# Rounding steps of two quantisations and masked attention keys moved from VectorE to ScalarE in a two-layer transformer kernel

### What does this kernel compute?

```python
def _act_quant(x):
    scale = QB / jnp.clip(jnp.max(jnp.abs(x), axis=-1, keepdims=True), 1e-05, None)   # QB = 127
    q = jnp.clip(jnp.round(x * scale), -QB - 1, QB) / scale
    return x + jax.lax.stop_gradient(q - x)
...
normed = _layernorm(hidden_states, ln_w, ln_b)      # hidden_states: a mix of the 32 rows of each sample
q, k, v = _bitlinear(normed, Wq), _bitlinear(normed, Wk), _bitlinear(normed, Wv)   # 32, 8 and 8 heads of 16
q, k = _rope(q), _rope(k)
attn = softmax(q @ k.T * scale)                     # within a sample, a key head serves 4 query heads
x = x + _bitlinear((attn @ v), Wo)
x = x + ffn(mix(x))                                 # 16 gated experts of 56, the best 2 of them weighted
```

### What was edited?

The multiplication that rounds, once per quantisation and tile, becomes an activation on ScalarE (`round1`, `round2`), and the clamp a step of its own on VectorE behind it (`clip1`, `clip2`). The factor 1/127 is folded into the operation on the peak, so the later multiplication by 127 goes, and the scaling of the weights' factors by 1/127 goes as well; the reciprocal now comes ahead of the factors for dequantising. The masked keys (`km1`), one VectorE operation of 1024 columns, become 8 activations of 128 columns on ScalarE, ahead of the copy of the transposed queries (`qT1`). TensorE's list and its filler matmuls stay as they are.

```diff
-        weight.23 gs.1:1 xqT:0 weight.24 weight.25 weight.26 qT1:0 soft1.0:0 v1:0 weight.27 xqT:1 soft1.1:0 pT1.0:0
-        wide1:0 pT1.1:0 sum1:0 weight.28 weight.29 weight.30 qT1:1 weight.31 weight.32 weight.33 v1:1 oqT:0 soft1.0:1
-        soft1.1:1 pT1.0:1 weight.34 pT1.1:1 wide1:1 zs:0 weight.35 sum1:1 choose:0 oqT:1 silu.0:0 zs:1 weight.36
-        weight.37 weight.38 choose:1 weight.39 silu.1:0 weight.40 es.0:0 silu.0:1 es.1:0 weight.41 es.0:1 silu.1:1
-        es.1:1""",
+        weight.23 gs.1:1 round1:0 xqT:0 weight.24 weight.25 weight.26 km1:0 qT1:0 soft1.0:0 v1:0 weight.27 round1:1
+        xqT:1 soft1.1:0 pT1.0:0 wide1:0 pT1.1:0 sum1:0 weight.28 weight.29 weight.30 km1:1 qT1:1 weight.31 weight.32
+        round2:0 weight.33 v1:1 oqT:0 soft1.0:1 soft1.1:1 pT1.0:1 weight.34 pT1.1:1 wide1:1 zs:0 weight.35 sum1:1
+        round2:1 choose:0 oqT:1 silu.0:0 zs:1 weight.36 weight.37 weight.38 choose:1 weight.39 silu.1:0 weight.40
+        es.0:0 silu.0:1 es.1:0 weight.41 es.0:1 silu.1:1 es.1:1""",
...
-        gs.1:1 norm1:0 quant1:0 norm0:1 rope:0 km1:0 norm1:1 soft1.0:0 quant1:1 soft1.1:0 vb1:0 sum1:0 rope:1 o1:0
-        km1:1 quant2:0 soft1.0:1 soft1.1:1 x3:0 sum1:1 vb1:1 zs:0 o1:1 quant2:1 choose:0 silu.0:0 x3:1 zs:1 choose:1
+        gs.1:1 norm1:0 quant1:0 clip1:0 norm0:1 rope:0 norm1:1 soft1.0:0 quant1:1 clip1:1 soft1.1:0 vb1:0 sum1:0 rope:1 o1:0
+        quant2:0 clip2:0 soft1.0:1 soft1.1:1 x3:0 sum1:1 vb1:1 zs:0 o1:1 quant2:1 clip2:1 choose:0 silu.0:0 x3:1 zs:1 choose:1
...
+            elif name in ("round1", "round2"):
+                which = name[-1]
+                after(act, S, "scale" + which, i)
+                w = bank("mix1" if which == "1" else "turno", i)
+                a.activation(w, w, ACT.Identity, scale=small[:, i, 17:18], bias=magic[:, 0:1])\
+                    .then_inc(S["round" + which], 1)
...
+            elif name == "km1":
+                after(act, S, "turnk", i)
+                for g in range(KV):
+                    last = copy(km1[:, i, :].rearrange("p (b g k) -> p b g k", b=BT, g=KV)[:, :, g, :],
+                                bank("turnk", i)[:, 0:P].rearrange("p (b k) -> p b k", b=BT),
+                                scale=p4[:, P4["kmask"]][:, g:g + 1])
+                last.then_inc(S["km1"], 1)
...
             v.reciprocal(wscale[:, :], dequant[:, :]).then_inc(S["scales_made"], 1)
-            dve.wait_ge(S["scales_made"], 1)
-            v.tensor_scalar(dequant[:, :], dequant[:, :], 1.0 / QB, None, ALU.mult)
...
-        def quantize(src, i, which):
+        def peaks(src, i, which):
 
             peak, scale = small[:, i, 16:17], small[:, i, 17:18]
             done(v.tensor_reduce(peak, src, AX_X, ALU.max, apply_absolute_value=True))
-            done(v.tensor_scalar(peak, peak, 1e-5, None, ALU.max))
+            done(v.tensor_scalar(peak, peak, 1e-5, 1.0 / QB, ALU.max, ALU.mult))
+            v.reciprocal(scale, peak).then_inc(S["scale" + which], 1)
             r = (0, 3) if which == "1" else (3, 4)
             v.tensor_scalar(small[:, i, 12 + r[0]:12 + r[1]], dequant[:, r[0]:r[1]], peak, None, ALU.mult)\
                 .then_inc(S["absmax" + which], 1)
-            done(v.reciprocal(scale, peak))
-            done(v.tensor_scalar(scale, scale, QB, None, ALU.mult))
-            done(v.tensor_scalar(src, src, scale, MAGIC, ALU.mult, ALU.add))
-            v.tensor_scalar(xq[:, i, :], src, -MAGIC, QB, ALU.add, ALU.min).then_inc(S["xq" + which], 1)
...
             elif name == "quant1":
-                quantize(bank("mix1", i), i, "1")
+                peaks(bank("mix1", i), i, "1")
+            elif name in ("clip1", "clip2"):
+                which = name[-1]
+                after(dve, S, "round" + which, i)
+                v.tensor_scalar(xq[:, i, :], bank("mix1" if which == "1" else "turno", i), -MAGIC, QB, ALU.add, ALU.min)\
+                    .then_inc(S["xq" + which], 1)
...
-            elif name == "km1":
-
-                after(dve, S, "turnk", i)
-                v.tensor_tensor(km1[:, i, :].rearrange("p (b g k) -> p b g k", b=BT, g=KV),
-                                bank("turnk", i)[:, 0:P].rearrange("p (b k) -> p b k", b=BT).unsqueeze(2)
-                                .broadcast_to([P, BT, KV, C]),
-                                p4[:, P4["kmask"]].unsqueeze(1).unsqueeze(3).broadcast_to([P, BT, KV, C]), ALU.mult)\
-                    .then_inc(S["km1"], 1)
```

More of the change, by code:

```diff
@@ L191 @@
 val0 o0 out0 x1 x1b conv hp hturn hs_high hs_low latgate gsum up f sq turnf fs_high fs_low turns gs_high
-gs_low down var0 rstd0 x2 mix1 var1 rstd1 absmax1 xq1 turnx xqT q1 kv1
+gs_low down var0 rstd0 x2 mix1 var1 rstd1 absmax1 scale1 round1 scale2 round2 xq1 turnx xqT q1 kv1
 roped_q roped v1 added added_k vrep1 vb1 turnk km1 turnq qT1 score1 below1 exp1 turnp1 pT1 val1 sum1 o1
@@ L819, in _ @@
                 after(dve, S, "turno", i)
-                quantize(bank("turno", i), i, "2")
+                peaks(bank("turno", i), i, "2")
             elif name == "x3":
```

### What did one profiled run look like?

One profiled execution on the slowest core, in us unless ns is written; L12 is line 12 of the kernel. 1 busy time (PEld: TensorE's weight loads), 2 busy tenths in 40 slices (PEclk: granted clock), 3 DMA queues, 4 the chain that ended last, 5 costly groups with the idle time before them and its releaser, 6 DMA issues.

```text
span 153.3 us, 2310 instructions; the slowest of 8 cores (149.1 to 153.3 us)
## 1 busy us (share of the span) xinstructions
PE 146.7 (96%) x838; PEld 114.8 (75%) x842; DVE 98.6 (64%) x211; ACT 66.1 (43%) x139; POOL 64.6 (42%) x70
## 2 busy tenths in 40 slices
PE   6999999999999999999999999999999999999991
PEld 5877867964578886886777576777689779998880
DVE  1002678779797909929869999999837633944211
ACT  3140232882779969925005114666730322522000
POOL 7000003476179998701577242089000179361200
PEclk9999999999999988889999999999999999999999
DMA  5899999954405736400063601105800002000011
GB/s 117 189 304 291 325 350 321 324 218 135 137 2 154 203 101 196 122 0 0 0 146 110 224 4 43 77 2 182 230 3 0 4 3 66 0 0 4 0 68 68
DMA packets 6843, 18.10 MB, mean 118 GB/s; under 512 B 560, under 2 KB 1200, under 8 KB 6832
## 3 DMA queue, kind: packets, MB, share of 16 engines
q1 hardware_dynamic: 6832, 17.96, 38.8%
HBM read 17.43 MB, written 0.52 MB: 117 GB/s over the span
## 4 chain that ended last, share of the span: by engine, by line
PE 82%; DVE 13%; issue 2%; POOL 1%; ACT 0%; DVEq 0%; POOLq 0%
PE psum L177 14%; PE psum L179 13%; PE psum L178 13%; PE psum L893 11%; PE psum L1022 3%; PE psum L941 2%; PE psum L978 2%; DVE psum L782 1%; PE psum L962 1%; PE psum L899 1%; PE psum L1076 1%; PE psum L951 1%; PE psum L1015 1%; PE psum L1008 1%; PE psum L1055 1%
## 5 line engine op out<-in xcount | busy, mean ns | idle before, releaser
L382 POOL TENSOR_TENSOR w_low<-stage,w_high 128x512 fp32r<-128x512 f32 (+2 forms) x42 | 51.0, 1237 | 39.9 <-ACT w_high L415 39.8
L893 PE MATMUL psum<-ones 128*128 128x512 f32 x87 | 29.5, 478 | 1.4 <-POOL ones L359 1.4
L415 ACT ACTIVATE w_high<-stage 128x512 fp32r<-128x512 f32 (+2 forms) x42 | 23.5, 595 | 1.3 <-DMA stage<-in_down 1.1
L893 PEld LDWEIGHTS psum<-ones 128*128 128x128 f32 x87 | 18.5, 227 | 5.1 <-POOL ones L359 1.4
L415 ACT ACTIVATE arena<-psum 128x512 f32<-128x512 f32 (+3 forms) x22 | 11.3, 515 | 24.7 <-PE psum L885 11.5
L177 PE MATMUL psum<-w_high,h_split 128*128 128x448 f32 (+2 forms) x56 | 21.7, 387 | 0.0
L179 PE MATMUL psum<-w_high,h_split 128*128 128x448 f32 (+2 forms) x56 | 20.7, 369 | 0.0
L178 PE MATMUL psum<-w_low,h_split 128*128 128x448 f32 (+2 forms) x56 | 20.6, 369 | 0.0
L409 POOL TENSOR_TENSOR arena<-arena,choice 128x448 f32<-128x448 f32 x4 | 3.8, 938 | 20.3 <-DVE arena L854 20.3
L177 PE MATMUL psum<-w_high,inner_split 128*128 128x512 f32 x30 | 12.2, 407 | 0.0
L179 PE MATMUL psum<-w_high,inner_split 128*128 128x512 f32 x30 | 12.0, 401 | 0.0
(11 more groups left out here) (202 smaller groups left out, 271.2 us busy)
## 6 DMA issues: line engine op xcount, KB each, us to landing
bit_stage<-in_bits SPq DMA_DIRECT2D x1, 2560.0 KB, 21.9
stage<-in_up SPq DMA_DIRECT2D x4, 512.0 KB, 14.3
stage<-in_down SPq DMA_DIRECT2D x4, 512.0 KB, 3.7
stage<-in_g SPq DMA_DIRECT2D x4, 448.0 KB, 3.3
stage<-in_u SPq DMA_DIRECT2D x4, 448.0 KB, 3.5
stage<-in_d SPq DMA_DIRECT2D x3, 512.0 KB, 4.6
tables<-in_pack SPq DMA_DIRECT2D x1, 706.0 KB, 12.1
tables<-in_pack SPq DMA_DIRECT2D x1, 566.0 KB, 22.9
```

What stands on the lines that cost most here:

```text
L382: g.tensor_tensor(low, src, f32(high), ALU.subtract).then_inc(w_low, 1)
L415: copy = lambda dst, src, **k: a.activation(dst, src, ACT.Copy, **k)
L893: mm(bank(name, i, n), ones[:, 0:P], ones[:, :], start=True, stop=True)
```

### How long did it take before?

| | |
|---|---|
| median of 3 runs | 154.02 us (153.76 to 154.21) |
| the profiled execution's own time | 154.98 us |
| its span on the slowest core, and on all cores | 153.3 us, 149.1 to 153.3 us |
| granted TensorE clock, cores 0 to 3 and 4 to 7 | 0.981 to 0.982, 0.992 |
| busy: TensorE, VectorE, ScalarE, GpSimd | 146.7, 98.6, 66.1, 64.6 us |

### Did it help?

The edit cost 0.52% of the run time.

The changed kernel took 154.84 us (median of 4 runs, 154.55 to 154.90) against 153.98 us for the kernel before (4 runs, 153.76 to 154.21). The ratio is 1.0052, with a 95% interval of 1.0033 to 1.0072: slower by 0.80 us, 0.51 to 1.11.

The account below looks back on a forecast made before the run. It took the VectorE, ScalarE, TensorE relay of tile 0's attention, tile 1 queued behind, as the bound. ScalarE's queue moved the clip's end from 105.30 to about 105.95 us: +0.65, little regained, so 154.65 us, range 153.9 to 155.3.

Parts of the forecast that it names:

- The sum of ScalarE's queue: Before tile 0's second-quantisation clip: keys to 103.2, query copy 103.8, weight copies 104.7, rounding 105.25, clip 105.95 us, before 105.30.
- eight activations of 128 columns: Masked keys of tile 1 on ScalarE: about 2.2 us for eight, estimated from four that took 1.14 us.
- The rounding, taken as 0.6 us: ScalarE, second quantisation of tile 0: starts after two weight copies at about 104.7 us, takes 0.6, ends about 105.25.
- For tile 0 the change buys nothing: At tile 0, VectorE's saved time only lengthens its wait for the next mix, which released it at 87.19 us anyway.
- Little is made good later: After tile 0's second quantisation: of the +0.65 us, little is recovered in tile 1's softmax, tile 0's residual and the following mix.
- The way to the other side: ScalarE at tile 1's keys: activations overlap more, rounding slips in by about 103.8, time 153.4 us; chance of faster 0.12.

### Why was the prediction right?

It forecast 154.65 us (153.9 to 155.3), slower by about 0.65 us, because ScalarE's list becomes the late one at a single place: the second quantisation of tile 0. Measured were 154.84 us and a loss of 0.80 us (0.51 to 1.11).

- **The main cause** is that one in-order queue, ScalarE's, was given two things at that place: eight activations for the masked keys of tile 1, and behind them, after the query copy and two weight copies, a rounding that VectorE and TensorE both wait for. VectorE stood 1.99 us for that rounding, and TensorE reached the quantised output 4.65 us after the transposes of the attention output, where it took 3.98 us before: 0.67 us, which no later stage gives back. Neither part alone costs more than a small share of that. With the keys back on VectorE and the roundings left on ScalarE the kernel took 154.26 us (ratio 1.0009, 1.0000 to 1.0018); with the keys on ScalarE and the quantisation whole on VectorE 153.99 us (0.9993, 0.9983 to 1.0002). With both in place and only the rounding moved ahead of the two weight copies it took 154.29 us (1.0015, 1.0006 to 1.0024).
- **The sum of ScalarE's queue gave the right time, though not by the right terms throughout.** It put the end of the clip at 105.95 us on the old time axis, 4.53 us after the transposes of the attention output; it was 4.55 us. In it, eight activations of 128 columns were to take 2.2 us: 2.17. Its terms set end to end give 106.2 us, though (101.1 + 2.2 + 0.6 + 1.0 + 0.6 + 0.69), 0.2 us more than it said, and it gave no reason for the difference. The trace has one: the keys began 0.10 us before the recorded end of the activations ahead of them, and the query copy, the weight copies and the rounding 0.17 to 0.19 us. The rounding, taken as 0.6 us from copies of the same width, took 0.82 us, but began 0.27 us earlier than forecast (3.01 us after those transposes, not 3.28); that the two errors nearly cancelled is luck.
- **"For tile 0 the change buys nothing" held.** VectorE's wait for the next mix grew from 0.24 to 1.38 us. With the keys of tile 1 back on VectorE, the kernel took 154.18 us with those of tile 0 on ScalarE and 154.26 us with them on VectorE as well.
- **"Little is made good later" held**: from the quantised output of tile 0 to the attention output of tile 1 the traces show 9.46 us in both kernels, and from there to the end 38.44 us in both.
- **The way to the other side did not open.** It was that the eight activations would overlap more and the rounding slip in early, for 153.4 us. The eight activations overlapped no more than the four of the old trace, and the rounding began 3.01 us after the transposes of the attention output, not about 2.4.
- **What the prediction left out** is small. From the transposes of the quantised input of tile 0 to those of its attention output the changed kernel is 0.08 us shorter. In the first quantisation of tile 1, in that stretch, the clip starts 2.14 us after the peak reduction where it started 2.21 us after it: the multiplication by 127 is gone from VectorE and the factors for dequantising come behind the reciprocal. Nor did the prediction ask how late TensorE would be if only the keys were late. Its scores of tile 1 wait for the late query copy, so that even with the rounding moved ahead it reaches the quantised output 4.20 us after the transposes of the attention output, against 3.98. The size that I expected of this before that run was wrong: I had the scores end 0.2 to 0.3 us later than they did. In the same run ScalarE's copy of the values of tile 1 is late too, and TensorE reaches the attention output of tile 1 13.63 us after the one of tile 0, against 13.44 in the kernel before.

The traced stages make +0.59 us of the timed +0.80 us. The rest is inside the interval and wasn't located.

The mis-sized rounding shows in the trace as 0.60 us for a copy of 512 columns and 0.74 to 0.82 us for a rounding, which takes its scale and its bias per partition from SBUF. The Trainium skill, in "ScalarE: Activation LUTs", section "What ACT_TABLE_LOAD costs", prices an activation with immediate operands at 186 ns and 0.833 ns per column, and each per-partition pointer operand at about 93 ns more. For 512 columns that is an estimate of 613 ns plain and 799 ns with both as pointers. The trace agrees with both.

### What carries over to other kernels?

Before work is moved from a busy engine to an idler one, look at the list of the receiving engine at that very place, not at its share of the span: ScalarE was busy for 43% of the span here and had no gap where both pieces landed. Two moves that are each nearly free (+0.14 and -0.11 us here) can cost together (+0.80 us) when the second waits behind the first in one queue. A short operation that two engines wait for belongs ahead of copies that nobody waits for yet: moving one word of a list gave back 0.57 us of 0.80, with some 0.3 us of doubt, and 0.48 us of 0.59 in the traces. Then look at what is late next: here it was a copy of the values, further down the same list.

### What did the runs show of the hardware that was not expected?

A 128x512 activation with both scale and bias per partition took 0.74 to 0.82 us on ScalarE where a plain copy of this shape from PSUM took 0.60 us and the same step on VectorE 0.76 us, so the handed-over rounding is no faster than the one it replaced. Up to ScalarE's next gap, the activations behind the eight for the keys show longer times as well: 0.66 us for the query copy, 0.82 us for the rounding and 0.44 us for the copy of the values, against 0.60, 0.74 and 0.36 us where the keys were back on VectorE. The cause of this is not shown. Eight key activations of 128 columns took 2.17 us for what one VectorE operation of 1024 columns did in 1.22 us.
